# Scan and quantized feed-forward layer on 8 cores: element-wise work moved from GpSimd to VectorE, and a residual sum moved into a DMA

## The diff under test

- The three sums of the gate and up weights go from GpSimd to VectorE, two units (1024 columns) at a time instead of one. All weight roundings are on ScalarE; 12 of 32 were on VectorE.
- Two of the three gate-times-up products of a round go from GpSimd to VectorE; GpSimd keeps the quarter 12.
- Hidden rows of half 0 are rounded five rounds after their round, where it was four; half 1 was at five already.
- In the second pass of the down weights, VectorE rounds and clips slab k in the same round, and the load of the next slab is issued in that round, to be used in the next one.
- x is added to h in DRAM, by 64 accumulating DMAs that GpSimd issues, one in each gate/up round. In the down stage GpSimd computes no more; it loads h + x into four buffers (before: h and x into two each, and a sum on GpSimd), and the scaling of three of four tiles is on VectorE.
- The visits of weight units are spread over the scan steps otherwise, and orders on the queues follow.

```diff
@@ plan
-            n = (max(0, s - 5) if s < 22 else (17, 18, 19, 20)[s - 22] if s < 26 else
-                 20 + -(-(s - 25) * 24 // 21) if s < 47 else 44 if s < 50 else 44 + 2 * (s - 49) if s < 52 else
-                 min(60, s - 3))
+            n = (max(0, s - 5) if s < 22 else (17, 18, 19, 20)[s - 22] if s < 26 else
+                 20 + -(-(s - 25) * 24 // 17) if s < 43 else 44 if s < 46 else
+                 44 + -(-(s - 45) * 12 // 14) if s < 60 else s - 3)
@@ SyncE queue, gate/up rounds
-                while n_down < 32 and r >= (sums[n_down - 1][0] if n_down else 3):
-                    load_down(n_down)
-                    n_down += 1
+                if r == 3:
+                    load_down(0)
+                for k, (at_round, on_act) in enumerate(sums):
+                    if at_round == r and not on_act:
+                        load_down(k + 1)
+                if 30 <= r < 61:
+                    load_down(r + 3)
+                if r >= 5:
+                    store_q(r - 5, 1)
                 if 30 <= r <= 61:
-                    load_down(r + 2)
+                    store_down(r - 30)
...
-                if 31 <= r <= 62:
-                    store_down(r - 31)
-                if r >= 4:
-                    store_q(r - 4, 0)
@@ GpSimd
-            def load_operands(n):
...
-                e.dma_start(out=hy[p][:], in_=d_hT[b, k % 2, mp]).then_inc(hy_in[p], 16)
-                e.dma_start(out=xy[p][:], in_=d_xT[b, k % 2, mp]).then_inc(xy_in[p], 16)
+            def add_x(k):
+                b, half, mp = k // 8, k // 4 % 2, k % 4
+                e.dma_start(out=d_hT[b, half, mp], in_=d_xT[b, half, mp], accum_op=OP.add, max_dma_last_dim=2048).then_inc(hx_sum, 16)
+
+            def load_residual(n):
                 dd, k = divmod(n, 4)
                 b, j = divmod(dd, 2)
+                if n >= 4:
+                    e.wait_ge(dve_y, n - 3)
+                e.dma_start(out=hy[n % 4][:], in_=d_hT[b, k % 2, j + 2 * (k in (1, 2))]).then_inc(hy_in[n % 4], 16)
...
-            for n in range(64):
-                dd, k = divmod(n, 4)
-                residual(n)
-                if k != 2:
-                    dequant(n)
-                if n >= 1 and n + 1 < 64:
-                    load_operands(n + 1)
+            for n in range(4, 64):
+                load_residual(n)
@@ VectorE
+            def weight_sums(v):
...
+                b11, b12, b21, b22, t1, t2, t4 = (w[:, a, (c - 1) * 512:(c + 1) * 512] for a in range(7))
...
+                e.tensor_tensor(t1, b12, b11, OP.subtract, saturate=False).then_inc(dve_wt, 1)
+                e.wait_ge(dve_wt, k + 1)
+                e.tensor_tensor(b12, b22, b12, OP.subtract, saturate=False).then_inc(dve_wt, 1)
+                e.wait_ge(dve_wt, k + 2)
+                e.tensor_tensor(t2, b12, b11, OP.add, saturate=False).then_inc(dve_wt, 1)
+                e.wait_ge(dve_wt, k + 3)
+                e.tensor_tensor(t4, b21, t2, OP.subtract, saturate=False).then_inc(dve_wt, 1)
+            def hidden(r, k):
+                h = H[r % 5][:, 0, 0:512] if k == 11 else H[r % 5][:, 1, 512:1024]
+                e.wait_ge(act_g[k], r + 1)
+                e.wait_ge(dve_c11 if k == 11 else dve_c22, 2 * r + 2)
+                e.tensor_tensor(h, h, (s1 if k == 11 else U3)[UP][:], OP.mult).then_inc(hid[k], 1)
+            def out_scale(n):
...
+                e.tensor_tensor(y[:], y[:], half.to_broadcast([128, 2, 256]), OP.mult).then_inc(dve_bc, 1)
@@ VectorE, gate/up rounds
                 if r:
+                    hidden(r - 1, 22)
                     h21(r - 1)
...
-                if 31 <= r <= 62:
-                    down_clip(r - 31)
+                if 30 <= r <= 61:
+                    down_round(r - 30)
+                    down_clip(r - 30)
...
                 c22(r, GATE)
                 c22(r, UP)
+                hidden(r, 11)
...
-                if 30 <= r <= 61:
-                    down_round(r - 30)
```

More of the change, by code:

```diff
@@ L84, in put @@
         self.units.append((mat, second, u, slot, load, keep))
-    def on_vector(self, v):
-        mat, second, u, _, _, _ = self.units[v]
-        return bool(second) and u % (2 if mat == GATE else 4) == 0
     def number(self):
@@ L92, in number @@
         self.before, self.over, self.load_no = {}, {}, {}
-        self.abs_no, self.act_no, self.vec_no, self.clip_no = {}, {}, {}, {}
-        self.clip_of = {}
+        self.abs_no, self.round_no, self.clip_no = {}, {}, {}
+        self.pair_no = {}
         self.last_abs, self.keep_before = {}, {}
@@ L112, in number @@
                 self.over[v] = [last[k] for k in under if k in last]
-                into = self.vec_no if self.on_vector(v) else self.act_no
-                into[v] = len(into) + 1
+                self.round_no[v] = len(self.round_no) + 1
                 self.clip_no[v] = len(self.clip_no) + 1
-                self.clip_of[(mat, u)] = self.clip_no[v]
+                if u % 2:
+                    self.pair_no[(mat, u)] = len(self.pair_no) + 1
             last[slot] = v
@@ L276, in build_program @@
         o21 = [tile("o21_0", 7), tile("o21_1", 3)]
-        hy = [tile("hy0", 8), tile("hy1", 11)]
-        xy = [tile("xy0", 9), tile("xy1", 12)]
+        hy = [tile(f"hy{j}", k) for j, k in enumerate((8, 9, 11, 12))]
         bc = [at("bc0", [128, TB], F32, 180224 + 2048 * 10), at("bc1", [128, TB], F32, 180224 + 2048 * 13)]
@@ L334, in build_program @@
         dve_scan, dve_msum, dve_mscale = sem("dve_scan"), sem("dve_msum"), sem("dve_mscale")
-        dve_wround, dve_clip = sem("dve_wround"), sem("dve_clip")
-        pool_decay, pool_wt = sem("pool_decay"), sem("pool_wt")
+        dve_clip, dve_wt = sem("dve_clip"), sem("dve_weight_sums")
+        pool_decay = sem("pool_decay")
         dve_x, dve_xq, dve_dx, dve_xc = sem("dve_x"), sem("dve_xq"), sem("dve_dx"), sem("dve_xc")
@@ L343, in build_program @@
         act_g = {k: sem(f"act_silu{k}") for k in (11, 12, 21, 22)}
-        pool_h = {k: sem(f"pool_h{k}") for k in (11, 12, 22)}
+        hid = {11: sem("dve_h11"), 12: sem("pool_h12"), 22: sem("dve_h22")}
         dve_h21, dve_amax, dve_qs = sem("dve_h21"), sem("dve_amax"), sem("dve_qscale")
@@ L357, in build_program @@
         act_bc = sem("act_bc")
[L358 to L361, removed]
+        hx_sum = sem("hx_sum")
+        hy_in = [sem(f"hy_in{j}") for j in range(4)]
+        dve_o21, dve_bc, dve_y = sem("dve_o21"), sem("dve_bc"), sem("dve_y")
         y_out = [[sem(f"y{k}_out{j}") for j in range(2)] for k in (11, 22, 21, 12)]
@@ L450, in load_down @@
                     e.wait_ge(dve_clip, 32)
-                elif k <= 32:
+                elif k < 33:
                     sums_done(e, k)
@@ L532, in _ @@
                 if r >= 5:
-                    store_q(r - 5, 1)
+                    store_q(r - 5, 0)
                 if n == 2 and i < PAIRS - 1:
@@ L555, in _ @@
                     store_dp(i - 1)
-                if 31 <= r <= 62:
-                    store_down(r - 31)
-                if r >= 4:
-                    store_q(r - 4, 0)
+                if n == 2 and i < PAIRS - 2:
+                    for t in range(2):
+                        load_ffn_x(2 * i + 4 + t)
+                for k, (at_round, on_act) in enumerate(sums):
+                    if at_round == r and on_act:
+                        load_down(k + 1)
+            store_q(59, 0)
             store_q(59, 1)
@@ L580, in _ @@
                     else:
-                        e.wait_ge(pe_p[3], ALL + 2 * b)
-                        e.wait_ge(dve_t2, 2 * b)
+                        e.wait_ge(pe_p[4], ALL + 2 * b)
                     turn_b(b + 1, 0, 0, B11, b11_in)
+                    turn_b(b + 1, 0, 1, B12, b12_in)
                 if dd:
+                    store_y(4 * dd - 2)
                     store_y(4 * dd - 1)
                 if ahead:
-                    turn_b(b + 1, 0, 1, B12, b12_in)
+                    if b:
+                        e.wait_ge(pe_p[3], ALL + 2 * b)
                     turn_b(b + 1, 1, 1, B22, b22_in)
@@ L607, in store_h @@
                             in_=hx[s % 3][:].rearrange("p (h c) -> p h c", h=2)).then_inc(h_out[s % 3], 16)
[L609 to L624, removed]
             def down_weight_sums(k):
@@ L635, in down_weight_sums, with hidden @@
                 e.tensor_tensor(p3, a12, p6, OP.subtract, saturate=False).then_inc(pool_dt, 1)
[L637 to L643, removed]
+            def hidden(r):
+                h = H[r % 5][:, 0, 512:1024]
+                e.wait_ge(act_g[12], r + 1)
+                e.wait_ge(dve_c12, 2 * r + 2)
+                e.tensor_tensor(h, h, Vu[r % 2][:], OP.mult).then_inc(hid[12], 1)
             def hidden_row(r, t):
@@ L653, in hidden_row @@
                 e.tensor_scalar(qtr[t][:], H[r % 5][:, t, :], -MAGIC, 1.0, OP.add, OP.mult).then_inc(pool_q[t], 1)
-            def load_operands(n):
+            def add_x(k):
```

(121 more changed lines are left out.)

39 lines of the change are left out of this document (4 added, 35 removed).

## The computation

```python
x = L0_attn_x                                   # (8, 4096, 1024) f32
xn = layernorm(x)
# scan: gates from three 1024x1024 products
x_scan = sigmoid(xn @ Wg + bg) * tanh(xn @ Wv + bv)
a = 0.001 + 0.998 * sigmoid(xn @ Wd + bd)
h = linear_scan(x_scan, a)                      # h[t] = a[t] h[t-1] + x_scan[t]
# feed-forward: rows quantized to 8 bits, weights to -1, 0, 1
gate = silu(bitlinear(xn, w_gate))              # 1024 -> 4096
up = bitlinear(xn, w_up)                        # 1024 -> 4096
out = x + h + bitlinear(gate * up, w_down)      # 4096 -> 1024

def bitlinear(x, w):
    xq = clip(round(x * 127 / max|x|), -128, 127) * max|x| / 127     # per row
    wq = clip(round(w / mean|w|), -1, 1) * mean|w|
    return einsum('bsi,oi->bso', xq, wq)
```

## Where the time went without the edit

| | |
|---|---|
| median of 3 runs | 2030.16 us |
| lowest and highest | 2028.36 and 2065.65 us |
| profiled execution, its own time | 2028.0 us |
| its span on the slowest core | 2026.5 us (cores: 1997.4 to 2026.5) |
| TensorE matmul busy | 1623.3 us, 80% |
| VectorE busy | 1169.5 us, 58% |
| ScalarE busy | 865.9 us, 43% |
| GpSimd busy | 972.7 us, 48% |
| chain that ended last | DMA 30%, PE 22%, issue 13%, GpSimd 12%, VectorE 10% |

### Profiler output for the unedited kernel

One profiled execution on the slowest core, in us unless ns is written; L12 is line 12 of the kernel. 1 busy time (PEld: TensorE's weight loads), 2 busy tenths in 40 slices (PEclk: granted clock), 3 DMA queues, 4 the chain that ended last, 5 costly groups with the idle time before them and its releaser, 6 DMA issues.

```text
span 2026.5 us, 30601 instructions; the slowest of 8 cores (1997.4 to 2026.5 us)
## 1 busy us (share of the span) xinstructions
PE 1623.3 (80%) x8870; PEld 888.1 (44%) x8870; DVE 1169.5 (58%) x1570; ACT 865.9 (43%) x1220; POOL 972.7 (48%) x956
## 2 busy tenths in 40 slices
PE   5898787855888898899988888898486778787884
PEld 2443333322333343333433333343275667666763
DVE  4765677788766576676787767776412322332231
ACT  4675364443556666666655556565220000000000
POOL 0221676698633343444655656565324334433444
PEclk9999988977989999999999999999798899889887
DMA  9896384436254355353534454446957897779853
GB/s 296 300 320 177 112 267 151 146 114 187 84 103 98 91 125 115 110 114 89 121 88 118 114 118 118 123 97 157 210 104 168 136 181 156 152 166 167 154 138 114
DMA packets 312547, 298.92 MB, mean 148 GB/s; under 512 B 225088, under 2 KB 258112, under 8 KB 311872
## 3 DMA queue, kind: packets, MB, share of 16 engines
q1 hardware_dynamic: 295808, 244.39, 50.1%
q0 software_dynamic: 16000, 52.44, 9.2%
q10 hardware_dynamic: 576, 0.15, 0.1%
HBM read 177.35 MB, written 74.47 MB: 124 GB/s over the span
## 4 chain that ended last, share of the span: by engine, by line
DMA 30%; PE 22%; issue 13%; POOL 12%; DVE 10%; SPq 6%; ACT 5%; DVEq 1%; POOLq 0%; ACTq 0%
PE pb L1416 15%; DMA xy<-xT 14%; DMA wds<-wdown 7%; PE pb L1499 7%; SPq L473 3%; DMA scr_wd<-comb 3%; POOL o L693 2%; DVE hx L1026 2%; ACT H L1239 2%; POOL hy L669 1%; SPq L434 1%; DMA bc<-scr_dp 1%; DMA slot<-wup 1%; POOL Wu L620 1%; DMA xnT<-tr 1%
## 5 line engine op out<-in xcount | busy, mean ns | idle before, releaser
L1416 PE MATMUL pb<-Wg,xc 128*128 128x512 fp8e4 x1792 | 484.2, 395 | 135.2 <-ACT s1g L1205 55.1
L1416 PE MATMUL pb<-Wu,xc 128*128 128x512 fp8e4 x1792 | 479.5, 392 | 3.0 <-POOL Wu L624 3.0
L1499 PE MATMUL pb<-xnT,Wa 128*128 128x512 bf16 x1536 | 360.4, 396 | 40.0 <-ACT sg L1293 36.2
L1416 PEld LDWEIGHTS pb<-Wg,xc 128*128 128x128 f16 x1792 | 175.6, 100 | 376.3 <-issue 191.4
L1462 PE MATMUL pb<-B,Wd 128*128 128x256 f16 x2048 | 251.3, 286 | 93.7 <-DVE o L981 80.8
L1416 PEld LDWEIGHTS pb<-Wu,xc 128*128 128x128 f16 x1792 | 180.3, 101 | 231.4 <-issue 33.1
L1462 PEld LDWEIGHTS pb<-B,Wd 128*128 128x128 fp8e4 x2048 | 209.1, 103 | 131.1 <-issue 97.7
L1499 PEld LDWEIGHTS pb<-xnT,Wa 128*128 128x128 bf16 x1536 | 154.0, 102 | 231.7 <-issue 73.1
L1462 PE MATMUL pb<-T,Wd 128*128 128x256 f16 x1536 | 186.6, 285 | 48.0 <-ACT o L1259 48.0
L653 POOL TENSOR_SCALAR qtr<-H 128x1024 f16<-128x1024 f32 x128 | 143.4, 1121 | 150.9 <-ACT H L1246 133.0
L684 POOL TENSOR_TENSOR hy<-hy,xy 128x512 f32<-128x512 f32 x64 | 81.5, 1274 | 279.5 <-DMA xy<-xT 279.5
(11 more groups left out here) (103 smaller groups left out, 2080.3 us busy)
## 6 DMA issues: line engine op xcount, KB each, us to landing
xin<-x SPq DMA_DIRECT2D x64, 512.0 KB, 6.3
wds<-wdown SPq DMA_DIRECT2D x64, 512.0 KB, 4.3
scr_q<-qtr SPq DMA_DIRECT2D x128, 256.0 KB, 3.9
slot<-wup SPq DMA_DIRECT2D x28, 1024.0 KB, 6.1
slot<-wgate SPq DMA_DIRECT2D x24, 1024.0 KB, 10.5
scr_hT<-hx POOLq DMA_DIRECT2D x64, 256.0 KB, 5.2
hy<-scr_hT POOLq DMA_DIRECT2D x64, 256.0 KB, 3.8
xy<-xT POOLq DMA_DIRECT2D x64, 256.0 KB, 4.2
```

What stands on the lines that cost most here:

```text
L1416: mm = e.matmul(pb[bank][:], xc[i % 2][:, X_SIDE[p], c * 128:(c + 1) * 128], w[:, W_SIDE[p], c * 512:(c + 1) * 512], start=(c == 0 and p i ...
L1499: mm = e.matmul(bank[:], Wa[:, t * 1024 + c * 128:t * 1024 + (c + 1) * 128], xnT[b % 2][:, c, :], start=(c == 0), stop=(c == 7))
```

## A guess before measuring

It took GpSimd's loop to bound the down stage, GpSimd's weight sums the scan stage's end, and late slabs and slow GpSimd products to cost gate/up time: 2030 - 85 - 25 - 40 = 1880 us, range 1825 to 1955.

## Timing with the edit

Faster: a run takes 7.3% less time than it did.

The changed kernel takes 1880.76 us (1880.73 to 1883.52) against 2029.26 us for the kernel before, medians of four runs each: a ratio of 0.9273, 95% interval 0.9255 to 0.9291.

What follows compares the result with a forecast made beforehand.

Steps and rivals of the forecast that it cites:

- mechanism of the main stage: Down stage: GpSimd's loop of waiting for x, adding, scaling and reissuing holds VectorE and TensorE; without it TensorE runs nearly back to back.
- 85 us off the down stage: Down stage: loads of x and GpSimd's arithmetic leave the loop, with four buffers; TensorE then waits mainly for transposed rows; 85 us.
- 25 off the scan stage: End of scan stage: weight sums on GpSimd hold back the first gate products; moving them to VectorE, 82% busy, gains 25 us.
- 40 off the gate/up stage: Gate/up stage, 64 rounds: TensorE loses 56 us in 474 to late slabs and slow GpSimd products; 40 us off expected.
- 70 us for them: Scan stage: estimated cost of the weight sums on VectorE, in pairs, 64 operations; 12 roundings leave VectorE.
- the way to a slower kernel: Gate/up stage: VectorE paces, accumulating DMAs delay slabs and row stores, 3 us more a round; about 2154 us; slower: chance 0.05.
- a mean DMA share of 0.45: Gate/up stage: DMA share from the profile before, given as the reason why delays by accumulating DMAs were unlikely.
- the pacer: Gate/up stage, part of the slower case: VectorE, at about 12 of 14.8 us a round, would set the pace.

## Review

### Why the prediction was right in its sum and wrong in its parts

The prediction gave 1880 us, and the kernel takes 1880.76. Its bounds, direction and mechanism of the main stage held. The closeness of the sum is chance: it took 85 us off the down stage, 25 off the scan stage and 40 off the gate/up stage; by means over the cores these gave 125, 4 and 22.

**Main cause: in the down stage GpSimd's loop was taken out.** Before, GpSimd loaded h and x for an output tile into one of two buffers, waited for them, added them, scaled the result, and could load again only when VectorE had used the tile. TensorE's idle time there fell from 166 to 62 us, and the stage from 587.0 to 461.6 us. With the loads and the arithmetic of before put back, and VectorE's order of the tiles with them, the stage is 580.3 us again and the kernel 1988.1 us, on a chip where the kernel before took 2058.86 us. In steps from there: with the arithmetic taken off GpSimd the stage is 529.3 us; with one load of h + x in place of two loads and a sum on VectorE, through two buffers, 477.5; with four buffers 464.2 (the last two on another chip of about the same speed). So, in this order, the arithmetic weighs 51 us, the second load with its sum 52, and the buffers 13. In another order the weights differ: with one load a tile and four buffers in place, the scaling put back on GpSimd cost nothing (453.7 us).

What the second load and the two buffers cost came only in small part from tiles that landed late. With x loaded apart and no arithmetic on GpSimd, TensorE was idle for 44 of 340 us in the middle of the stage, and for 42.8 of them it waited for ScalarE, which stood waiting for the scales of the next rows (103.1 us in five waits). GpSimd issues the load of these scales behind tile loads that wait for a used buffer. With h + x through two buffers TensorE waited 14.4 us for ScalarE, and with four not at all. This is read from the traces; no run moved the loads of the scales alone.

**The step that was mis-sized: 85 us for the down stage, measured 125.** The prediction started from TensorE's waits for VectorE and ScalarE in the stage, 106 us, and kept some 20 of them for transposed rows. In the last 375 us none of the waits is left (369.80 busy); those for transposed rows stand at the stage's start, where two waits behind such rows, of 20.75 and 22.5 us, make up most of the 62 us of idle time. And the prediction left the clock out: with its waits gone, TensorE was granted 0.99 of its clock where it had 0.88, and a matmul of this stage fell from 119.6 to 111.2 ns, about 30 us over 3584 matmuls. The lower granted clock beside the waits held a second gain behind the first.

**Scan stage: 25 us expected, 4 measured.** The prediction took the weight sums off GpSimd, gave VectorE 70 us for them and expected TensorE's waits to shrink. The cost was nearly right: the 64 sums take 1.23 us each on VectorE, 79 us, and VectorE's other work got shorter as GpSimd fell quiet, so that its busy time hardly rose (from 200 to 480 us, before and then after):

```profile
200.00:480.00 280.00, 203.96 (x902) 89.48 (x902) 210.58 (x236) 130.69 (x168) 203.76 (x170) 0.88 0.53 164
```

```profile
200.00:480.00 280.00, 202.39 (x910) 90.03 (x910) 216.68 (x290) 154.29 (x181) 62.93 (x74) 0.87 0.54 172
```

What failed is the step from a free GpSimd to a shorter stage. The sums now stand in VectorE's fixed order, four in a row ahead of the scan and of the normed rows that TensorE transposes. TensorE's waits up to 490 us, on the same core before and then after, moved from the gates to these rows:

```profile
PE pb L1360 <- DVE tr L769: 47.1, 6, 20.5
PE pb L1499 <- ACT sg L1293: 36.2, 8, 12.0
```

```profile
PE pb L1339 <- DVE tr L719: 71.6, 7, 19.6
...
PE pb L1478 <- ACT sg L1271: 11.7, 2, 7.5
```

24.5 us were gained on one and 24.5 lost on the other. Two of the waits, 14.11 and 15.77 us, end behind a row that VectorE makes after four sums and a scan; the first of them:

```profile
332.46 0.59 PE L1339 MATMUL pb<-ident_sb,tr 128*128 128x128 bf16 x4 [14.11 <-DVE tr L719]
```

This rests on the two traces. The weight units were also spread over the steps otherwise, and no run put the sums or the spread back alone.

**Gate/up stage: 40 us expected, 22 measured.** What the prediction named as the way to a slower kernel, accumulating DMAs that delay slabs and row stores, is real, though smaller than it feared. On one chip the stage took 909 and 912 us in two kernels without these DMAs and 951 us in two with them: 40 us. Of these, 32 fell into rounds 30 to 61, in which slabs are stored, and 6 into the rounds before. A slab's store landed 4 to 5 us after its issue without them and 6 to 9 us with them; VectorE's clip waited for it (25 to 30 us from 920 to 1390 us without them, 59 to 60 with them), and TensorE behind it. On the first chip TensorE's waits for ScalarE in that window fell from 47.7 us before to 9.8 after, but those for VectorE's sums rose from 2.7 to 38.7 (means over 8 cores). Writing the slab in long runs did not help (951.2 us). Issuing the DMAs two to a round in the first half made the slab rounds 26 us shorter and the rounds before 39 us longer (959.1 against 947.3 us for the stage). So the cost hangs on which transfers an engine waits for in the same rounds, and on how many fall into one; it is no fixed price for each DMA. The prediction waved this off with a mean DMA share of 0.45; the waits were set by how late single transfers landed. If the DMAs cost the same on the first chip, the rest of the change brought about 60 us to this stage there; that is an estimate, as it was not run there.

VectorE at about 12 us a round did not become the pacer: without the accumulating DMAs the same VectorE work fitted into 909 us, 14.2 us a round, less than the 948.5 us of before, although that was another chip, on which the kernel before took 1.5% longer.

The trade of the DMAs as a whole pays: loading x in the down stage through two buffers saves those 40 us of the gate/up stage and costs 66 in the down stage (529.3 us, against 463.3 in a kernel of that chip that has the DMAs and four buffers).

### What to carry to other kernels

Where an engine loads, waits, computes and frees a buffer in one in-order loop, look at what comes in series within one turn of it, and at what else stands behind the loop in the same order: here a second load with its sum, and 2.6 us of arithmetic a tile, cost some 50 us each, and much of the first came through a load of scales that was issued late. The scaling beside loads that ran ahead cost nothing. Work that is moved into DMAs isn't free because the mean DMA share is low: look for the transfers that an engine waits for in the same rounds, and price a later landing of each. And moving work from a full engine to another moves it into that engine's order; ask what now stands behind it.

### What the runs showed of the hardware

VectorE's work with two operands in SBUF was slower while GpSimd computed. In the kernel before, the scan took 1298 ns from 30 to 200 us, where GpSimd was busy 22% of the time, and 2019 ns from 200 to 480 us, where GpSimd made the weight sums and was busy 73%; in the kernel after, with GpSimd at 22% in both, it took 1287 and 1296 ns.

```profile
L1026 DVE TENSOR_TENSOR_SCAN hx<-sd,carry,sg 128x512 f32<-128x512 f32 x27 | 35.0, 1298 | 14.9 <-POOL sd L697 12.2 <-DVE sg L1019 2.7
```

```profile
L1026 DVE TENSOR_TENSOR_SCAN hx<-sd,carry,sg 128x512 f32<-128x512 f32 x35 | 70.7, 2019 | 33.2 <-POOL sd L697 30.6 <-DVE sg L1019 2.6
```

```profile
L999 DVE TENSOR_TENSOR_SCAN hx<-sd,carry,sg 128x512 f32<-128x512 f32 x37 | 48.0, 1296 | 14.4 <-POOL sd L653 10.2 <-DVE sg L992 4.2
```

Over 35 scans that is 25 us which came back to VectorE. The Trainium skill, page "SBUF — State Buffer", section "Who interferes with whom", says that a VectorE instruction with two SBUF inputs contends with a GpSimd instruction that reads SBUF; these rows agree (1296 against 2019 ns).
